# A two-layer vision tower on one core: blank products at the start, bulk loads issued later, new orders in the second MLP and the second attention

## The chip, the cores and the metric

The kernel runs on one NeuronCore of one Trainium2 chip. The metric is the device time of one execution in microseconds (us). Lower is better. The engines are named as the profile names them: PE multiplies matrices (PEld is its weight load), DVE and ACT work element by element, POOL is a third such engine, and SP issues most of the transfers. Each engine runs its own list of instructions in the order written, and semaphores tie the lists together.

## The reference

Sixteen images of 96x96x3 are cut into 36 patches each, so there are 576 tokens of 256 features. All arithmetic is float32.

```
h = patches(x) @ W_proj.T + b_proj + pos_emb
h = layernorm(h + attn0(h))     # 16 heads of 16, 4 key/value heads, rope, causal window of 128;
                                # its output goes through silu(o @ W1.T) @ W2.T  ("the first MLP")
h = layernorm(h + ffn0(h))      # ternary weights: r = relu(x @ fc.T + gate * x @ v.T @ b.T @ u.T); r*r @ proj.T
h = layernorm(h + attn1(h))     # 16 heads, rope, causal window of 128, then @ Wout
h = layernorm(h + moe(h))       # layernorm, router picks one of 8 experts, shared expert beside it
```

## The kernel before, in words

The 576 tokens are kept feature-major, 128 partitions by two chunks of 256 features, in two halves of 288 tokens (H = 0 and 1). Nearly every stage is written out once per half, and each engine's order is written by hand. There is no planner: what stands in the engine's block is what it runs.

The places that matter here, in the order of time:

- **Start.** SP issues the patches of the first half (three transfers), ACT issues the patch weights `wp0` to `wp5` and `qkv0`. PE's `embed(H, m, k)` (L1165) waits for `wp{k}` and the patches of step k. It does the whole first half (12 products), then two products of the second half; the rest of the second half is done in `second_half`, behind the first projections (L1192) and values (L1202) of the first attention. A float32 product is two instructions in the trace, so these 14 products are 28 rows there.
- **Bulk loads.** SP's list issues, behind the small tensors, `w_proj` and `w2` at once, then waits for the whole embedding (`embedded` 4), because `w1` and `w_fc` are put where the patches lay (`under(6, ...)`). Then come `w1`, `w_fc`, `qkv1`, `w_out`, the shared expert (into `sh`) and experts 0 and 1. Expert 2 waits for the second MLP's first products of both halves to be through (`down_done` 8), expert 3 for the end of the second attention.
- **First attention and first MLP.** PE alternates scores (L1230, L1239), transposes of the softmax weights (L1251), weighted values (L1268) and transposes of the heads (L1279), four sets of four images per layer. The first MLP's up products are L1363, its down products L1336; DVE makes the ternary weights of `w_fc` (L756 and on) and of `w_proj` in between.
- **Second MLP.** For each of 2 x 8 steps i, PE does `fc_part(i)` (four products, L1442) and `u_part(i)` (one product, L1448, which needs `t4` of that half). ACT then does a relu (L666) and a square (L669), POOL another square (L454), DVE the difference `square_low` (L973), and PE the two-part `down_part` (L1456). `t4` of a half comes from a chain: PE `low_rank(H)` (L1424), ACT `low_rank` (L653), PE `mixed(H)` (L1431), ACT `high_part` (L657), DVE `t_low` (L966). For H = 1 that chain is threaded into the steps of the first half: PE has `low_rank(1)` behind step 5 and `mixed(1)` behind step 6; ACT has both its parts behind steps 5 and 6. A wait for `t_lo_ready` 4 stands ahead of the first `down_part`.
- **The norm behind it.** `norm(n, H)` is, on DVE, the moments (L901 to L911), a wait for POOL's `rsqrt` (L437) and the normalization (L914). PE's `back` (L1352) turns the result feature-major again, and DVE's `feature_major` (L954) copies it into `hT`. Norm (1, 0) stands behind all 16 `square_low`. POOL's `rsqrt(2)` stands behind three memsets that prepare `v17` for the second attention (L458, L461).
- **Opening of the second attention.** PE does `projections(1, 0)` (L1192), the values of sets 0 and 1 (L1220), then `between()`, which is here `back(1, 1)`, and then `projections(1, 1)`. DVE's first rope (L780) stands behind `feature_major(1, 1)`.

## Time and profile before

| | us |
|---|---|
| three runs | 287.89, 289.69, 292.19 |
| median | 289.69 |
| the profiled execution | 287.07 |
| its span, first to last instruction | 285.3 (mean granted clock 0.972) |
| PE busy in the span | 249.1 (87%) |
| DVE, ACT, POOL busy | 149.5, 97.7, 43.2 |
| chain that ended last: PE, DVE, ACT | 70%, 13%, 8% |

The profile is one execution. "Granted clock" is the share of full TensorE speed in a stretch: 1.00 is 2.4 GHz and 0.50 is 1.2 GHz. In an answer of the timeline or of the chain the first number is the start in us from the span's start and the second the length in us; a bracket gives the idle time ahead of the group and what ended it. "issue" as the one that ended it means that no semaphore was waited for.

### The profile page before, as it was taken

What the parts mean: (1) busy time and instruction counts of PE and PEld (TensorE: products, weight loads), DVE (VectorE), ACT (ScalarE), POOL (GpSimd) and SP (SyncE); (2) the same over time, 40 slices, a digit from 0 to 9 for tenths busy, and PEclk for the clock granted to TensorE, in tenths of its full rate; (3) what the DMA queues carried; (4) which work ended last, traced back from release to release, by engine and by line L of the source; (5) the groups of instructions that cost most, each with busy time, mean ns of one, the idle gap of its engine ahead of it and who ended that gap; (6) DMA issues with size and microseconds to landing.
All of it is one profiled execution on the core that took longest, in us unless ns stands there. A gap on an engine that the chain in (4) does not pass through costs nothing.

```text
span 285.3 us, 5740 instructions
## 1 busy us (share of the span) xinstructions
PE 249.1 (87%) x2336; PEld 176.7 (62%) x2336; DVE 149.5 (52%) x328; ACT 97.7 (34%) x215; POOL 43.2 (15%) x65
## 2 busy tenths in 40 slices
PE   3999878999999997979997799889988999999840
PEld 2776757777778765976656678668752443443630
DVE  0147837956595476465498665766532111122065
ACT  1152743444300866712547362114211223322100
POOL 8000000010001044541000000320700111111201
PEclk9999969999999999997999999999999999999996
DMA  7945990000000000029400000896251010000132
GB/s 236 367 193 222 420 439 29 2 5 0 2 0 0 0 2 0 0 52 415 198 2 2 2 3 2 320 352 141 61 138 35 0 39 18 21 18 18 39 83 83
DMA packets 10346, 28.25 MB, mean 99 GB/s; under 512 B 2065, under 2 KB 7697, under 8 KB 8657
## 3 DMA queue, kind: packets, MB, share of 16 engines
q1 hardware_dynamic: 8640, 24.87, 24.0%
q0 software_dynamic: 672, 1.64, 1.8%
q10 hardware_dynamic: 1008, 1.38, 1.4%
q8 instruction: 19, 0.31, 0.4%
q14 instruction: 7, 0.05, 0.1%
HBM read 24.60 MB, written 3.28 MB: 98 GB/s over the span
## 4 chain that ended last, share of the span: by engine, by line
PE 70%; DVE 13%; ACT 8%; issue 5%; POOL 1%; DMA 1%; POOLq 0%; DVEq 0%
PE ps L1598 10%; PE ps L1336 7%; PE ps L1363 6%; PE ps L1192 6%; PE ps L1621 4%; PE ps L1165 4%; PE ps L1251 4%; PE ps L1528 4%; PE ps L1521 3%; PE ps L1268 3%; PE ps L1442 2%; PE ps L1220 2%; ACT late L559 2%; PE ps L1239 2%; PE ps L1611 2%
## 5 line engine op out<-in xcount | busy, mean ns | idle before, releaser
L1598 PE MATMUL ps<-ex,soft 128*64 x64 | 30.4, 599 | 1.3 <-ACT soft L703 1.3
L1600 PE MATMUL ps<-ex,soft 128*64 128x512 f32 x64 | 30.4, 599 | 0.0
L1122 DVE SCALAR_TENSOR_TENSOR big<-big,ps 128x512 f32<-128x512 f32 x8 | 5.5, 686 | 36.4 <-ACT big L710 36.4
L1251 PE MATMUL ps<-cst,soft 128*128 128x128 f32 x128 | 18.4, 288 | 1.6 <-ACT soft L551 0.8
L1268 PE MATMUL ps<-ex,late 128*64 128x34 f32 x512 | 17.0, 226 | 2.4 <-issue 1.4
L1165 PE MATMUL ps<-ex 128*128 128x288 f32 x48 | 14.9, 478 | 4.5 <-DMA ex<-in_patches 4.5
L1268 PEld LDWEIGHTS ps<-ex,late 128*64 128x64 f32 x512 | 16.0, 139 | 4.1 <-issue 2.4
L559 ACT ACTIVATE late<-ps 128x288 f32<-128x288 f32 x32 | 13.1, 410 | 13.5 <-PE ps L1251 13.0
L1251 PEld LDWEIGHTS ps<-cst,soft 128*128 128x128 f32 x128 | 14.4, 145 | 4.7 <-ACT late L559 2.4
L1363 PE MATMUL ps<-oT,ex 128*128 128x288 f32 x64 | 16.2, 409 | 0.9 <-ACT oT L564 0.5
L1521 PE MATMUL ps<-hT,sh 128*128 128x288 f32 x64 | 16.4, 409 | 0.2 <-DVE big L1022 0.2
L1598 PEld LDWEIGHTS ps<-ex,soft 128*64 128x64 f32 x64 | 8.0, 136 | 13.4 <-issue 12.6
L1621 PE MATMUL ps<-ex,oT 128*64 x64 | 15.5, 384 | 0.8 <-ACT oT L719 0.8
L817 DVE TENSOR_REDUCE small<-ps 128x32 f32<-128x1152 f32 x8 | 10.9, 1357 | 9.8 <-PE ps L1239 9.7
L1336 PE MATMUL ps<-big,w_sb 128*128 128x288 f32 x64 | 15.8, 406 | 0.0
L504 POOL DMA_INDIRECT routed<-big,yidx x8 | 7.7, 962 | 53.8 <-ACT big L728 53.8
L1165 PEld LDWEIGHTS ps<-ex 128*128 128x128 f32 x48 | 10.7, 228 | 7.8 <-DMA ex<-in_w_patch 4.4
L1623 PE MATMUL ps<-ex,oT 128*64 128x256 f32 x64 | 15.5, 385 | 0.0
L1363 PEld LDWEIGHTS ps<-oT,ex 128*128 128x128 f32 x64 | 11.9, 190 | 4.3 <-ACT oT L564 0.7
L1336 PEld LDWEIGHTS ps<-big,w_sb 128*128 128x128 f32 x64 | 12.1, 190 | 3.3
L1521 PEld LDWEIGHTS ps<-hT,sh 128*128 128x128 f32 x64 | 11.8, 190 | 3.6 <-issue 0.7
L454 POOL TENSOR_TENSOR ex<-late 128x288 f32<-128x288 f32 x16 | 11.5, 719 | 11.0 <-ACT late L666 11.0
(196 smaller groups left out, 500.3 us busy)
## 6 DMA issues: line engine op xcount, KB each, us to landing
ex<-in_experts SPq DMA_DIRECT2D x8, 1536.0 KB, 11.7
ex<-in_patches SPq DMA_DIRECT2D x6, 288.0 KB, 6.0
sh<-in_shared SPq DMA_DIRECT2D x1, 1536.0 KB, 12.5
slot_in<-late SPq DMA_DIRECT2D x8, 128.5 KB, 14.4
soft<-slot_in SPq DMA_DIRECT2D x8, 128.5 KB, 2.6
ex<-in_w_proj SPq DMA_DIRECT2D x1, 1024.0 KB, 7.0
w_sb<-in_w SPq DMA_DIRECT2D x1, 1024.0 KB, 8.9
ex<-in_w SPq DMA_DIRECT2D x1, 1024.0 KB, 4.8
```

Source lines behind the costliest of these rows:

```text
L559: nc.scalar.activation(pT[:, 4 * r:4 * r + 4, :, :], src, ACT.Copy).then_inc(ring_free, 1)
L1165: last = mm(ps[:, 4 + 2 * H + m, 0:HALF], wp_sb[:, k, m * P:(m + 1) * P], pat_sb[:, k, cols(H)], start=(k == 0), stop=(k == PC - 1))
L1192: last = mm(ps[:, raw_bank(n, i), 0:HALF], w[:, k, i * P:(i + 1) * P], hT[:, k, cols(H)], start=(k == 0), stop=(k == DC - 1))
L1251: last = tr(into[:, j * P:(j + 1) * P], soft[:, n % 2, 2 * t:2 * t + 2, :].rearrange("p a b -> p (a b)"), ident)
L1268: last = mm(ps[64 * q:64 * q + 64, 6 + r, h * (HD + 1):(h + 2) * (HD + 1)], pflat[:, at:at + 64], v17[:, q, 2 * s + r, h:h + 2, :], start= ...
L1336: last = mm(ps[:, model(n, H) + m, 0:HALF], w[:, k, m * P:(m + 1) * P], src[:, k, cols(H)], start=(k == 0), stop=(k == depth - 1))
L1363: last = mm(ps[:, i % 4, 0:HALF], w1_sb[:, k, m * P:(m + 1) * P], oT[:, k, cols(H)], start=(k == 0), stop=(k == DC - 1))
L1521: last = mm(ps[:, up_bank(i, g), 0:HALF], sh[:, at + k * INNER + m * P:at + k * INNER + (m + 1) * P], hT[:, k, cols(H)], start=(k == 0), s ...
L1598: mm(into[0:PART, :], xsT[:, s % 2, k, 0:PART], ex[:, bass.ds(expert[s] * EW + begin, INNER)], start=(k == 0), stop=(k == DC - 1))
L1600: last = mm(into[PART:SLOT, :], xsT[:, s % 2, k, PART:SLOT], ex[:, s * EW + begin:s * EW + begin + INNER], start=(k == 0), stop=(k == DC - 1))
L1621: mm(bank(6)[0:PART, 0:D], hmT[:, s % 2, k, 0:PART], ex[:, bass.ds(expert[s] * EW + begin, D)], start=(k == 0), stop=(k == IC - 1))
L1623: last = mm(bank(6)[PART:SLOT, 0:D], hmT[:, s % 2, k, PART:SLOT], ex[:, s * EW + begin:s * EW + begin + D], start=(k == 0), stop=(k == IC ...
```

## The change

- **Blank products.** DVE first clears a small bf16 tile, `blank`, and PE multiplies it with itself eight times (128x512) into bank 0, ahead of the first embedding product. Bank 0 is written anew later.
- **Bulk loads.** `w_fc` goes into `sh` and `w1` into the place of `fcT`, so neither waits for the embedding: these two are now issued at the start, in the place of `w_proj` and `w2`. Then SP waits for the end of the first attention's values (`o_done` 4) and issues `w2`, `w_proj`, `qkv1`, `w_out` and experts 0 and 1. The shared expert, whose place `w_fc` now uses, waits for the fourth transposition of the ternary weights.
- **Second MLP.** PE's `low_rank(1)` moves from behind step 5 to behind step 4; ACT's `low_rank(1)` from behind step 5 to behind step 2, its `high_part(1)` from behind step 6 to behind step 5. The wait for `t_lo_ready` 4 ahead of `down_part(0, 0)` goes (each `u_part` of the second half still has it).
- **Norm (1, 0).** It is cut in two: the moments stand ahead of the last `square_low`, the normalization behind it. POOL's `rsqrt(2)` moves ahead of the memsets of `v17`.
- **Opening of the second attention.** `between()` moves ahead of the values of sets 0 and 1.

```diff
-        w1_sb = under(6, 0, DC, HID)
-        fc_nat = under(6, DC * HID, HC, D)
+        fc_nat = sh[:, 0:HC * D].rearrange("p (a b) -> p a b", a=HC)
...
+        w1_sb = nc.alloc_sbuf_tensor_at("w1_sb", [P, DC, HID], F32, offset=next_place())
         fcT = sb("fcT", [P, DC, HID], F32R)
...
+        blank = nc.alloc_sbuf_tensor_at("blank", [P, 512], BF16, offset=next_place() + 4 * 3840)
...
# SP
+            sp.dma_start(fc_nat, w_fc).then_inc(L["fc"], 16)
+            sp.dma_start(w1_sb[:], w1).then_inc(L["w1"], 16)
+            sp.wait_ge(o_done, SETS)
+            sp.dma_start(w2_sb[:], w2).then_inc(L["w2"], 16)
             sp.dma_start(proj_nat, w_proj).then_inc(L["proj"], 16)
-            sp.dma_start(w2_sb[:], w2).then_inc(L["w2"], 16)
-            sp.wait_ge(embedded, 4)
-            sp.dma_start(w1_sb, w1).then_inc(L["w1"], 16)
-            sp.dma_start(fc_nat, w_fc).then_inc(L["fc"], 16)
             sp.dma_start(qkv1_sb[:], qkv1).then_inc(L["qkv1"], 16)
             sp.dma_start(wo_sb[:], w_out).then_inc(L["wo"], 16)
-            sp.dma_start(sh[:], shared).then_inc(L["shared"], 16)
-            for e in (0, 1, 2, 6, 7, 3, 4, 5):
+            for e in (0, 1, None, 2, 6, 7, 3, 4, 5):
+                if e is None:
+                    sp.wait_ge(tern_done, 4)
+                    sp.dma_start(sh[:], shared).then_inc(L["shared"], 16)
+                    continue
...
# POOL
+            rsqrt(2)
             pool.wait_ge(up_done, 4 * HC)
             pool.wait_ge(mid_ready, 4 * HC)
             nc.gpsimd.memset(vflat[:, 0:512], 0.0).then_inc(v_again, 1)
...
-            for n in range(2, 4):
-                rsqrt(n)
+            rsqrt(3)
...
# ACT, in the second MLP
+                if i == 2:
+                    low_rank(1)
                 if i == 5:
-                    low_rank(1)
-                if i == 6:
                     high_part(1)
...
# DVE
+            V.memset(blank[:], 0.0).then_inc(blank_zero, 1)
             dve.wait_ge(L["bias"], 32)
...
+                if i == 2 * HC - 1:
+                    norm_start(1, 0)
                 square_low(i)
-            norm(1, 0)
+            norm_end(1, 0)
...
# PE
+            def keep_warm(n, into):
+
+                for j in range(n):
+                    mm(bank(into), blank[:, 0:P], blank[:], start=True, stop=True)
+
+            pe.wait_ge(blank_zero, 1)
+            keep_warm(8, 0)
             for k in range(PC):
...
                 projections(layer, 0, w, stage)
+                if layer == 0:
+                    grouped_values(qkv0_sb, 0)
+                between()
                 if layer:
                     set_values(0)
                     set_values(1)
-                else:
-                    grouped_values(qkv0_sb, 0)
-                between()
-                if layer:
                     projections(1, 1, w, stage)
...
-                if i == 5:
+                if i == 4:
                     low_rank(1)
                 if i == 6:
                     mixed(1)
-            pe.wait_ge(t_lo_ready, 4)
             down_part(0, 0)
```

The changed kernel has other line numbers: L1442 is L1462 there, L1448 is L1468, L1424 is L1444, L1192 is L1213, L1220 is L1241, L1352 is L1372, L1345 is L1365, L973 is L985, L901 to L914 are L907 to L920 and L895 is L901.

PE before, in the second MLP, from the end of step 4 to `low_rank(1)` (the row with `v_sb`; `x_hi` and `x_lo` rows are `fc_part`, rows with `uT` are `u_part`):

```order
L1448 MATMUL ps<-t_52,uT 128x288
L1442 MATMUL ps<-x_hi,fcT 128x288
L1442 MATMUL ps<-x_lo,fcT 128x288
L1442 MATMUL ps<-x_hi,fcT 128x288
L1442 MATMUL ps<-x_lo,fcT 128x288
L1448 MATMUL ps<-t_52,uT 128x288
L1424 MATMUL ps<-hT,v_sb 16x288 x2
```

And PE in the changed kernel, from the same `u_part` of step 4:

```order
L1468 MATMUL ps<-t_53,uT 128x288
L1444 MATMUL ps<-hT,v_sb 16x288 x2
L1462 MATMUL ps<-x_hi,fcT 128x288
L1462 MATMUL ps<-x_lo,fcT 128x288
L1462 MATMUL ps<-x_hi,fcT 128x288
L1462 MATMUL ps<-x_lo,fcT 128x288
L1468 MATMUL ps<-t_53,uT 128x288
```

`low_rank(1)` now stands one step, five products, earlier.

DVE before, at the end of the second MLP (`r_lo` is `square_low`, the rows with `BN` are the moments, `tm` is the normalized half):

```order
L895 SCALAR_TENSOR_TENSOR xT<-ps,small,hT 128x288 x2
L973 TENSOR_TENSOR r_lo<-ex,r_hi 128x288 x3
L901 BN_STATS small<-ps 96x6 x3
L904 BN_AGGR small<-small 96x2 x3
L911 TENSOR_SCALAR small<-small 96x3
L914 TENSOR_SCALAR tm<-ps,small 96x256 x3
```

DVE there in the changed kernel:

```order
L901 SCALAR_TENSOR_TENSOR xT<-ps,small,hT 128x288 x2
L985 TENSOR_TENSOR r_lo<-ex,r_hi 128x288 x2
L907 BN_STATS small<-ps 96x6 x3
L910 BN_AGGR small<-small 96x2 x3
L917 TENSOR_SCALAR small<-small 96x3
L985 TENSOR_TENSOR r_lo<-ex,r_hi 128x288
L920 TENSOR_SCALAR tm<-ps,small 96x256 x3
```

The last `square_low` now stands between the moments and the normalization.

PE before, at the opening of the second attention (`hT,qkv_sb` are projections, `qkv_sb,hT` values, `tm` is `back`):

```order
L1345 MATMUL ps<-cst,xT 96x128 x6
L1192 MATMUL ps<-hT,qkv_sb 128x288 x8
L1220 MATMUL ps<-qkv_sb,hT 36x256 x16
L1352 MATMUL ps<-cst,tm 128x96 x6
L1192 MATMUL ps<-hT,qkv_sb 128x288 x8
L1220 MATMUL ps<-qkv_sb,hT 36x256 x8
```

PE there in the changed kernel:

```order
L1365 MATMUL ps<-cst,xT 96x128 x6
L1213 MATMUL ps<-hT,qkv_sb 128x288 x8
L1372 MATMUL ps<-cst,tm 128x96 x6
L1241 MATMUL ps<-qkv_sb,hT 36x256 x16
L1213 MATMUL ps<-hT,qkv_sb 128x288 x8
L1241 MATMUL ps<-qkv_sb,hT 36x256 x8
```

`back(1, 1)` now stands ahead of the sixteen value products of sets 0 and 1.

## Rows read from the trace of the kernel before

**Rows 1.** Windows: stretch, PE, PEld, DVE, ACT, POOL busy, granted clock, DMA, GB/s.

```profile
37.40:44.10 6.70, 5.58 (x88) 4.04 (x90) 1.75 (x3) 1.85 (x5) 0.00 (x0) 0.50 0.89 377
129.75:132.95 3.20, 3.20 (x8) 2.17 (x8) 2.17 (x9) 0.41 (x1) 1.00 (x3) 0.50 0.99 415
92.00:98.00 6.00, 5.66 (x53) 5.38 (x51) 2.66 (x8) 4.79 (x11) 0.00 (x0) 1.00 0.00 0
```

**Rows 2.** Timeline of PE at the start.

```profile
4.45 9.80 PE L1165 MATMUL ps<-ex 128*128 128x288 f32 x28 [4.45 <-DMA ex<-in_patches]
6.50 2.13 PE L1165 MATMUL ps<-ex 128*128 128x288 f32 x4
10.70 1.62 PE L1165 MATMUL ps<-ex 128*128 128x288 f32 x6
```

**Rows 3.** Timeline: bf16 products at half clock, and SP's first issues.

```profile
0.73 1.48 SPq L368 DMA_DIRECT2D ex<-in_patches  x3
...
40.41 1.12 PE L1230 MATMUL ps<-mask_bf 128*128 128x288 bf16 x4 [1.12 <-ACT ex L571]
```

**Rows 4.** Timeline of PE: the stalled products, the last values, first down products.

```profile
45.53 1.48 PE L1268 MATMUL ps<-ex,late 128*64 128x34 f32 x45 [0.85 <-issue]
...
60.47 2.06 PE L1268 MATMUL ps<-ex,late 128*64 128x34 f32 x64 [0.50 <-ACT late L559]
...
75.80 11.80 PE L1336 MATMUL ps<-big,w_sb 128*128 128x288 f32 x48
```

**Rows 5.** DMA issues of 20 to 50 us: KB each, us to landing.

```profile
ex<-in_experts SPq DMA_DIRECT2D x2, 1536.0 KB, 17.2
...
ex<-in_w SPq DMA_DIRECT2D x1, 1024.0 KB, 4.8
ex<-in_w_fc SPq DMA_DIRECT2D x1, 1024.0 KB, 6.9
```

**Rows 6.** Timeline of PE, ACT and DVE in the second MLP.

```profile
105.67 1.14 PE L1424 MATMUL ps<-hT,v_sb 128*16 128x288 f32 x4
106.01 0.48 ACT L666 ACTIVATE late<-ps,small 128x288 f32<-128x288 f32 x1
108.61 0.38 ACT L653 ACTIVATE oT<-ps 16x288 f32<-16x288 f32 x1
109.14 0.72 PE L1431 MATMUL ps<-oT,ex 16*128 16x288 f32 x2 [1.47 <-ACT oT L653]
109.89 0.41 ACT L657 ACTIVATE t<-ps 128x288 fp32r<-128x288 f32 x1
110.33 0.95 DVE L966 TENSOR_TENSOR t<-ps,t 32x288 fp32r<-32x288 f32 x2 [1.92 <-ACT t L657]
113.03 0.30 PE L1448 MATMUL ps<-t,uT 128*128 128x288 f32 x1
```

**Rows 7.** Timeline of POOL, DVE and PE around norm (1, 0).

```profile
123.01 0.46 DVE L973 TENSOR_TENSOR r_lo<-ex,r_hi 128x288 fp32r<-128x288 f32 x1 [0.63 <-POOL ex L454]
125.14 0.84 POOL L437 TENSOR_TENSOR small<-small 96x3 f32<-96x3 f32 x1 [0.67 <-POOL ex L461]
126.02 1.44 DVE L914 TENSOR_SCALAR tm<-ps,small 96x256 f32<-96x256 f32 x3 [1.01 <-POOL small L437]
127.52 0.72 PE L1352 MATMUL ps<-cst,tm 96*128 96x96 f32 x6 [1.42 <-DVE tm L914]
```

**Rows 8.** Timeline of PE and DVE at the opening of the second attention.

```profile
129.19 5.80 PE L1192 MATMUL ps<-hT,qkv_sb 128*128 128x288 f32 x16
...
131.86 1.44 DVE L914 TENSOR_SCALAR tm<-ps,small 96x256 f32<-96x256 f32 x3 [0.96 <-POOL small L437]
...
134.93 3.68 PE L1220 MATMUL ps<-qkv_sb,hT 128*36 128x256 f32 x32
139.04 0.82 DVE L954 COPY hT<-ps 128x288 f32<-128x288 f32 x2 [5.73 <-PE ps L1352]
139.92 4.15 PE L1192 MATMUL ps<-hT,qkv_sb 128*128 128x288 f32 x16 [0.67 <-DVE hT L954]
```

More of the change, by code:

```diff
@@ L269, in program @@
         mask_ready = sem("mask_ready")
+        blank_zero = sem("blank_zero")
         sh_act = sem("sh_act")
@@ L918, in rows_of, with norm_start @@
                 return ps[0:TILE, model(n, H) + t // 2, (t % 2) * D:(t % 2) * D + D]
-            def norm(n, H):
+            def norm_start(n, H):
                 dve.wait_ge(tm_done, 2 * n + H + 1)
@@ L924, in norm, with norm_end @@
                 moments(lambda t: rows_of(n, H, t), 2 * n + H)
+            def norm_end(n, H):
                 dve.wait_ge(rstd_ready, 2 * n + H + 1)
@@ L928, in norm @@
                 last.then_inc(tm_ready, 1)
+            def norm(n, H):
+                norm_start(n, H)
+                norm_end(n, H)
             def moments_twice(H):
```

## The prediction

> **What bounds the kernel now.** I read the chain that ended last first: PE holds 70% of it, DVE 13%, ACT 8%. So a microsecond counts where PE waits, or where it runs at half clock. Next I looked for the granted clock in the windows. It stands at 1.00 but for two stretches, 37.4 to 44.1 and 129.75 to 132.95, with 0.50, that is 1.2 GHz [rows 1]. A third slow stretch shows only in the timeline of PE: at 6.50 four products run over 2.13 us, at 10.70 six run over 1.62 [rows 2]. With 0.41 us for one at speed, the starts lie (1.62 - 0.41) / 5 = 0.24 us apart late, and 0.48 early. 28 products whose last starts at 4.45 + 9.80 - 0.41 = 13.84 have 27 gaps; 12 of 0.48 and 15 of 0.24 fill that time. So the first 12 run at half clock, and the clock rises 12 x 0.48 = 5.75 us after the first product. Last come PE's waits in the timeline: 1.47 us at 109.1 [rows 6], 1.42 at 127.5 [rows 7], 0.67 at 139.9 [rows 8], and 0.85 at 45.5 for which no semaphore is named [rows 4].
>
> **Blank products.** They remove nothing; they put work ahead of 4.45, where PE is idle. The memset of 512 columns costs DVE at most 512/288 of a 0.41 us copy [rows 8], 0.73, from about 0.73 on, when the first transfer is issued [rows 3]. DVE has nothing else to do then. PE starts at 1.45 at the latest. A bf16 product of 288 columns at half clock takes 1.12 / 4 = 0.28 us at most [rows 3], and half an f32 product's 0.48 at least; for 512 columns that is 0.43 to 0.50, and for eight 3.4 to 4.0. The image's first product then starts at 4.85 to 5.45, not 4.45. I take 4.85. If the clock again rises 5.75 us after the first work, that is at 7.2: five gaps of 0.48 and 22 of 0.24 put the last start at 4.85 + 7.7 = 12.57, where it was 13.84. **Gain 1.27.** Bounds: full clock from the first real product gives 4.85 + 27 x 0.24 = 11.4, a gain of 2.4; no effect on the clock loses the delay, 0.4 to 1.0. Data are not the next limit: PE waited for none of them after 4.45 though it took them in a row [rows 2].
>
> **Loads.** Six transfers leave 23 to 43 us and six start at the end of the first attention's values, 60.47 + 2.06 = 62.5 [rows 4]. What goes is the 0.85 us stall at 45.5, the only one of its kind on the chain; it came while or right after these loads ran, and the same products (L1268) at 60.47 run through in 2.06 us with no load beside them. **Gain 0.85**, bounds 0 (no link with the loads) and 0.85 (the chain holds no other). What is late next is `w2`, hidden by the first MLP. The transfer in the same place before, `w1` with six others behind it, landed 4.8 us after its issue, `w_fc` behind it 6.9 [rows 5]. So `w2` lands at 67.3 and `w_proj` near 69.4; PE wants `w2` at 75.8 [rows 4], DVE `w_proj` about then. That is some 8 us of cover; without it every microsecond is PE's. The shared expert and experts 2 on are wanted much later.
>
> **Second MLP.** Before, ACT does three relu-and-square pairs between 106.01 and 108.61, 0.87 each, and then `low_rank(1)`; PE's `mixed(1)` waits 1.47 for it, ACT's `high_part` follows at 109.89, DVE's `t_low` at 110.33, and the first `u_part` of the second half starts at 113.03 [rows 6]. Now PE's `low_rank(1)` stands one step earlier, 105.67 - 0.87 = 104.8, and ends by 105.95. ACT does its part when the square of step 2 ends, 106.1, for 0.4, then the three pairs until 106.5 + 2.6 = 109.1, then `high_part` until 109.5; `t_low` ends at 110.5. PE gets there by 110.2: `mixed(1)` at 107.3 without a wait, the last `fc_part` and `u_part` of this half to 108.6, two `down_part` to 109.7 (their wait for `t_lo_ready` is gone), one `fc_part`. So that `u_part` starts at 110.6, not 113.03. **Gain 2.4.** Bounds: 1.5 if only the named wait goes, 2.8 if ACT is quicker.
>
> **Norm.** The moments start when the last but one `square_low` ends, 0.63 us ahead of 123.01, at 122.4, not behind the last one; they take the 1.6 us that lie between the last one and POOL's 125.14 less its 0.1 us of handing over [rows 7]. POOL has no memsets ahead of its power and starts at 124.2; the normalization starts at 125.07, not 126.02, since the last `square_low` fits beside POOL. PE needs that one only for its last `down_part`, at about 125.6. **Gain 0.95**, bounds 0.5 and 1.4 (PE has other work until 126.1). The memsets of `v17` follow POOL's power; ACT wants them ten microseconds later.
>
> **Opening.** `back(1, 1)` ahead of the values puts DVE's copy (0.82) beside 3.68 us of value products; the 0.67 us wait goes [rows 8]. The added wait: `back` now needs the normalized half, ready at 131.86 + 1.44 = 133.30, and behind it on PE stand those value products. At full clock the projections end at 129.19 + 4.15 = 133.34, so there is no margin but no wait. **Gain 0.67**, bounds 0 and 0.95 (DVE's rope then starts over 3 us earlier and the scores can't wait for it).
>
> **Clock.** The second slow stretch follows PE's idle 1.42 us, of which 0.95 go. I take it as gone: 3.20 us at half clock give back 1.6, as L1192 shows itself with 5.80 there and 4.15 ten microseconds later [rows 8]. **Gain 1.65**, bounds 0 and 1.65. The first slow stretch lies among waits for ACT (1.12 us at 40.41 [rows 3]) that the change leaves; I take it as staying. Bounds: 0, and half of its 5.58 busy us, 2.8 [rows 1]. The Trainium skill, "TensorE: Matmul & The Clock Gate", Part 4 (PE-mode transpose), says that transposes do not count as PE work for the clock in the same way. By that, 1.5 us of transposes behind the shortened wait would still look idle, and the sum would be 1.65 less. The trace here leans against it: from 92 to 98 us PE does nothing but transposes and the clock stays at 1.00 [rows 1].
>
> **Sum.** 1.27 + 0.85 + 2.4 + 0.95 + 0.67 + 1.65 = 7.8 us. The profiled execution, 287.07, would be 279.3. The median of the runs, 289.69, is 2.6 above it; against it the forecast is 281.9.
>
> **Rivals.**
> The clock falls again at the second attention's opening, or in a new place. For it: it fell after a wait of 1.4 us at 127.5 and not after the 1.47 at 109.1, so more than the length of one wait decides. Against: little idle time is left there. 7.8 - 1.65 = 6.15, so 283.5.
> The blank products do not do what they say, because the clock does not count them. For it: nothing in this trace shows a rise ahead of real work. Then 7.8 - 1.27 - 0.4 = 6.1, so 283.6.
> Both slow stretches go, since all waits come at other moments. 7.8 + 2.8 = 10.6, so 279.1.
> ACT becomes the bound in the second MLP: 0.9 less, 282.8.
> Slower than before: `w2` lands late. If the six transfers share the engines instead of following one another, each lands with the last. Experts 0 and 1 took 17.2 us [rows 5]; the decision lies at 75.8 + 7.8 - 1.6 - 62.5 = 19.5 us, where PE's wait and a fall of the clock behind it (1.6) eat the gain. At 22 us PE waits 8.7, and the time is 289.69 - 7.8 + 8.7 + 1.6 = 292.2. Against: `w1` landed after 4.8 us with the same load behind it. The Trainium skill, "DMA: Bandwidth & Descriptors" (Queues, rings and completion order), warns that completion need not follow the order of issue within one queue; the three landings in rows 5 do follow it.
>
> **How the numbers follow.** Chances: the forecast 0.42, clock falls 0.22, both stretches gone 0.18, blanks idle 0.11, ACT 0.04, late `w2` 0.03. The range leaves out the last and the ends of the first: low 277.5 is both stretches gone with 1.2 more at the start (277.9, rounded outward); high 286.5 is the start losing 1.0, the clock falling and ACT binding: 281.9 + 2.3 + 1.65 + 0.9 = 286.75, rounded inward. About 2% is what a measurement of this kernel can tell, so the line is 283.9. The forecast and the case at 279.1 lie well under it; the two at 283.5 and 283.6 just under it, and count a little over half. That gives 0.74 faster, 0.24 within 2%, 0.02 slower.
>
> **What would show it.** Right: eight bf16 products end before 5.5 us and fewer than 8 of the image's products run 0.48 apart; no unnamed stall of the value products while the first attention runs; `mixed(1)` without a wait, and the next half's first `u_part` about 4 us behind it; under 0.6 us of idle time ahead of `back(1, 0)`; no idle time between values and projections of the second half; clock 1.00 from 125 to 150. Wrong: PE waiting in front of the first down products, waits for `t_low` over 1 us, or more stretches at 0.50 than before.

## The result, and the profile after

The changed kernel takes 276.27 us (median of 4 runs: 275.35, 275.68, 276.86, 278.96), the kernel before 289.49 beside it. The ratio is 0.955, with a 95% interval from 0.945 to 0.965. It is faster, and by 1.2 us more than the range allowed: the forecast was 281.9, with 277.5 as the low end. Runs over 1.5% above the fastest of their kernel count as slow and are left out of the ratios, medians and means given here (none of the changed kernel's, three of y1_blank_only's ten, five of the 50 of the kernel before). The profiled execution took 275.35 us, with a span of 273.5; before it was 287.07 and 285.3. The table below shows what was gained between fixed points of the program, read from the starts in the timelines of the two profiled executions.

| stretch, by PE's starts | before | after | gain | forecast |
|---|---|---|---|---|
| start to first projection (L1192 / L1213) | 14.09 | 11.62 | 2.47 | 1.27 |
| to the last values of the first attention (L1268 / L1289) | 46.38 | 43.16 | 3.22 | 0.85 |
| to the first down product (L1336 / L1356) | 15.33 | 15.33 | 0 | 0 |
| to `back(1, 0)` (L1352 / L1372), with the second MLP and its norm | 51.72 | 48.16 | 3.56 | 3.35 |
| to the first scores of the second attention (L1230 / L1251) | 18.70 | 16.10 | 2.60 | 2.32 |

The sum is 11.85; the spans differ by 11.8, so nothing behind these points moved. Two rows carry the miss: the first, and above all the second.

The windows of the kernel after, in the columns of [rows 1]: the stretch of the first attention where before stood at half clock, the one behind `back(1, 0)`, and one in the mixture of experts.

```profile
33.80:42.00 8.20, 6.67 (x156) 5.38 (x156) 4.19 (x7) 4.08 (x9) 0.00 (x0) 1.00 0.01 2
118.20:124.20 6.00, 5.69 (x29) 4.14 (x29) 4.59 (x15) 1.34 (x4) 1.00 (x3) 1.00 0.89 338
183.00:190.00 7.00, 6.76 (x41) 5.44 (x42) 4.84 (x24) 2.46 (x7) 1.34 (x2) 1.00 0.33 58
```

Both half-clock stretches of [rows 1] are gone, and so are the transfers that ran in the first of them (share 0.89 before, 0.01 now). The timeline of the kernel after, from the start to the first down product:

```profile
1.18 3.60 PE L1187 MATMUL ps<-blank 128*128 128x512 bf16 x8 [1.18 <-DVE blank L754]
4.62 7.15 PE L1179 MATMUL ps<-ex 128*128 128x288 f32 x28
...
33.80 2.22 PE L1272 MATMUL ps<-cst,soft 128*128 128x128 f32 x16 [1.52 <-ACT soft L556]
37.15 0.65 PE L1251 MATMUL ps<-mask_bf 128*128 128x288 bf16 x4 [1.12 <-ACT ex L576]
...
39.13 2.06 PE L1289 MATMUL ps<-ex,late 128*64 128x34 f32 x64
...
56.88 0.33 SPq L385 DMA_DIRECT2D w_sb<-in_w  x1
...
70.11 2.10 PE L1356 MATMUL ps<-big,w_sb 128*128 128x288 f32 x8
```

The image's 28 products take 7.15 us, against 9.80 in [rows 2]. The bracket at 37.15 shows the same wait of 1.12 us for ACT as [rows 3], but the four products behind it take 0.65, not 1.12. The values at 39.13 run through in 2.06, where [rows 4] has the stall of 0.85. `w2`, issued at 56.88, lands after 4.8 us (the row `w_sb` of the issues below), and the products at 70.11, which want it, wait for nothing.

The DMA issues of 50 to 75 us of the kernel after (KB each, us to landing):

```profile
ex<-in_experts SPq DMA_DIRECT2D x2, 1536.0 KB, 13.7
w_sb<-in_w SPq DMA_DIRECT2D x1, 1024.0 KB, 4.8
ex<-in_w_proj SPq DMA_DIRECT2D x1, 1024.0 KB, 6.9
```

The timeline of the second MLP, its norm and the opening, kernel after:

```profile
100.33 0.40 ACT L658 ACTIVATE oT<-ps 16x288 f32<-16x288 f32 x1
101.74 0.75 PE L1451 MATMUL ps<-oT,ex 16*128 16x288 f32 x2
103.22 0.39 ACT L662 ACTIVATE t<-ps 128x288 fp32r<-128x288 f32 x1
103.65 0.95 DVE L978 TENSOR_TENSOR t<-ps,t 32x288 fp32r<-32x288 f32 x2 [1.20 <-ACT t L662]
104.77 0.29 PE L1468 MATMUL ps<-t,uT 128*128 128x288 f32 x1
...
115.73 1.00 POOL L442 TENSOR_TENSOR small<-small 96x3 f32<-96x3 f32 x1 [1.10 <-DVE small L917]
118.27 0.71 PE L1372 MATMUL ps<-cst,tm 96*128 96x96 f32 x6 [0.43 <-DVE tm L920]
119.94 4.12 PE L1213 MATMUL ps<-hT,qkv_sb 128*128 128x288 f32 x16
...
128.41 4.15 PE L1213 MATMUL ps<-hT,qkv_sb 128*128 128x288 f32 x16
```

These answer to [rows 6 to 8]. `mixed(1)` (L1451) has no bracket: its wait of 1.47 is gone. `back(1, 0)` waits 0.43, not 1.42. The projections at 119.94 take 4.12, not 5.80, and those at 128.41 wait for nothing.

### The profile page after: what moved, and what is told of

Same layout as the page of the kernel before. It is cut to its first block, busy times and chain, and to the rows that moved or that the text cites. A ratio compares the mean times of both kernels' runs of the same rounds, so it can differ in the third digit from the quotient of the medians.

```text
span 273.5 us, 5756 instructions
## 1 busy us (share of the span) xinstructions
PE 245.0 (90%) x2344; PEld 173.2 (63%) x2344; DVE 149.6 (55%) x329; ACT 97.4 (36%) x215; POOL 43.7 (16%) x65
## 4 chain that ended last, share of the span: by engine, by line
PE 66%; DVE 16%; ACT 8%; issue 5%; POOL 3%; POOLq 0%; DVEq 0%; ACTq 0%
PE ps L1617 10%; PE ps L1356 7%; PE ps L1383 6%; PE ps L1640 5%; PE ps L1547 4%; PE ps L1272 4%; PE ps L1213 4%; PE ps L1540 4%; PE ps L1179 3%; PE ps L1289 2%; PE ps L1241 2%; DVE small L823 2%; ACT late L564 2%; DVE soft L831 2%; PE ps L1260 2%
## 5 line engine op out<-in xcount | busy, mean ns | idle before, releaser
L1272 PE MATMUL ps<-cst,soft 128*128 128x128 f32 x128 | 17.6, 279 | 2.3 <-ACT soft L556 1.5
L1289 PE MATMUL ps<-ex,late 128*64 128x34 f32 x512 | 16.5, 224 | 1.0 <-ACT late L564 1.0
L564 ACT ACTIVATE late<-ps 128x288 f32<-128x288 f32 x32 | 13.2, 412 | 11.3 <-PE ps L1272 10.8
L1272 PEld LDWEIGHTS ps<-cst,soft 128*128 128x128 f32 x128 | 13.7, 140 | 5.4 <-ACT late L564 2.4
L1289 PEld LDWEIGHTS ps<-ex,late 128*64 128x64 f32 x512 | 15.6, 138 | 2.3 <-ACT late L564 1.7
L1383 PE MATMUL ps<-oT,w_sb 128*128 128x288 f32 x64 | 16.2, 409 | 0.7 <-ACT oT L569 0.5
L1356 PE MATMUL ps<-big,w_sb 128*128 128x288 f32 x64 | 15.8, 406 | 0.0
L1383 PEld LDWEIGHTS ps<-oT,w_sb 128*128 128x128 f32 x64 | 11.9, 190 | 4.0 <-ACT oT L569 0.7
L1356 PEld LDWEIGHTS ps<-big,w_sb 128*128 128x128 f32 x64 | 12.1, 190 | 3.3
L1540 PEld LDWEIGHTS ps<-hT,sh 128*128 128x128 f32 x64 | 11.8, 190 | 3.6 <-issue 0.7
L459 POOL TENSOR_TENSOR ex<-late 128x288 f32<-128x288 f32 x16 | 11.8, 743 | 8.1 <-ACT late L671 7.3
L556 ACT ACTIVATE soft<-soft 128x576 f32<-128x576 f32 x16 | 10.4, 679 | 5.3 <-DVE soft L831 5.3
L1179 PE MATMUL ps<-ex 128*128 128x288 f32 x48 | 12.3, 412 | 0.0
## 6 DMA issues: line engine op xcount, KB each, us to landing
slot_in<-late SPq DMA_DIRECT2D x8, 128.5 KB, 13.7
```

The lines of the kernel that those rows point to most:

```text
L564: nc.scalar.activation(pT[:, 4 * r:4 * r + 4, :, :], src, ACT.Copy).then_inc(ring_free, 1)
L1179: last = mm(ps[:, 4 + 2 * H + m, 0:HALF], wp_sb[:, k, m * P:(m + 1) * P], pat_sb[:, k, cols(H)], start=(k == 0), stop=(k == PC - 1))
L1272: last = tr(into[:, j * P:(j + 1) * P], soft[:, n % 2, 2 * t:2 * t + 2, :].rearrange("p a b -> p (a b)"), ident)
L1289: last = mm(ps[64 * q:64 * q + 64, 6 + r, h * (HD + 1):(h + 2) * (HD + 1)], pflat[:, at:at + 64], v17[:, q, 2 * s + r, h:h + 2, :], start= ...
L1356: last = mm(ps[:, model(n, H) + m, 0:HALF], w[:, k, m * P:(m + 1) * P], src[:, k, cols(H)], start=(k == 0), stop=(k == depth - 1))
L1383: last = mm(ps[:, i % 4, 0:HALF], w1_sb[:, k, m * P:(m + 1) * P], oT[:, k, cols(H)], start=(k == 0), stop=(k == DC - 1))
```

## The experiments

The runs are told by the table's stretches, since each stretch comes out the same to 0.1 us whenever its code and its clock are the same. A whole run's time does not: the changed kernel's own 14 runs (over three series) lie between 275.35 and 278.96. "Start" is the first projection's start, "attention" from there to the last values of the first attention, "MLP" from the first down product to `back(1, 0)`, "opening" from there to the second attention's first scores, "experts" from the first router product to the shared expert's first down product (L1547 in the changed kernel). "changed", "a_again" and "a_third" are the same kernel; what the others are is said below, one by one. The stretches are those of the one profiled execution, the median is that of the kernel's runs.

| kernel | us (median) | start | attention | MLP | opening | experts |
|---|---|---|---|---|---|---|
| before | 289.49 | 14.09 | 46.38 | 51.72 | 18.70 | 24.13 |
| changed | 276.27 | 11.62 | 43.16 | 48.16 | 16.10 | 24.13 |
| a_again | 278.68 | 12.29 | 43.10 | 48.16 | 16.10 | 26.95 |
| a_third | 277.79 | 12.07 | 43.08 | 48.16 | 16.11 | 26.95 |
| x1_no_blank | 278.50 | 12.79 | 43.09 | 48.16 | 16.11 | 26.98 |
| x2_early_loads | 277.82 | 11.60 | 43.18 | 48.16 | 16.10 | 25.34 |
| x3_old_mlp | 281.55 | 11.79 | 43.17 | 50.71 | 16.11 | 26.95 |
| x4_old_opening | 277.53 | 11.97 | 43.08 | 48.15 | 17.03 | 24.12 |
| x5_old_loads | 279.37 | 11.83 | 45.55 | 48.13 | 16.11 | 26.97 |
| x7_wait | 281.85 | 11.90 | 47.76 | 48.14 | 16.12 | 26.96 |
| y1_blank_only | 284.72 | 11.71 | 45.35 | 52.79 | 17.02 | 25.33 |
| y2_loads_only | 283.63 | 13.58 | 43.19 | 53.23 | 17.09 | 25.34 |
| y3_old_norm | 278.86 | 12.41 | 43.10 | 49.14 | 16.05 | 24.11 |
| z2_fill_moe | 277.09 | 11.43 | 43.16 | 48.16 | 16.11 | 24.13 |
| z3_spread | 277.42 | 11.76 | 43.09 | 48.15 | 16.11 | 25.46 |
| z5_split | 275.21 | 12.45 | 43.09 | 48.14 | 16.11 | 23.50 |

**The blank products, taken out of the changed kernel.**

```diff
-            pe.wait_ge(blank_zero, 1)
-            keep_warm(8, 0)
```

> The changed kernel without its eight blank products (nothing of the reference is left out). Theory S, the cold products: the image's first product starts near 4.4 us again, ten or more of its products run 0.48 us apart, the first L1211-type projection comes 2.4 us later, and the rest of the kernel is as it was: 276.3 + 2.4 = 278.7 us. Theory P, the prediction's term: only 1.27 us, so 277.5. Theory B, the first slow stretch is gone because everything moved by 2.4 us: it comes back too, half clock for some 5 us between 35 and 47, 276.3 + 2.4 + 2.4 = 281.1.

Its timeline, PE's first row:

```profile
4.49 8.47 PE L1179 MATMUL ps<-ex 128*128 128x288 f32 x28 [4.49 <-DMA ex<-in_patches]
```

8.47 us is between the 7.15 with blank products and the 9.80 of [rows 2]. With starts 0.48 apart at half clock and 0.24 at speed, 28 products in 8.47 have (8.47 - 0.41 - 27 x 0.24) / 0.24 = 6.6 slow gaps; so the clock rose 3.2 us after the first product here and 5.75 after it before. (The granted clock of the windows reads 1.00 there; the slow start shows in the distances alone.) The lag differs between executions of the same start. Over the table, the three profiles without blank products begin the projections at 13.49 on average, the thirteen with them at 11.91: 1.6 us. The two groups do not overlap: 12.79 is the least without, 12.45 the most with them. That the median, 278.50, is near theory S is luck: this start is 1.17 later than the changed kernel's, near theory P's 1.27, and the profile has 2.8 us more in the experts, of which more below. Theory B is refuted in this profile: the slow stretch did not come back.

**The loads, put back into the changed kernel**, first without `w1` and `w_fc`, then with them.

```diff
# x2_early_loads
-            sp.wait_ge(o_done, SETS)
+            sp.wait_ge(embedded, 4)
             sp.dma_start(w2_sb[:], w2).then_inc(L["w2"], 16)
# x5_old_loads, SP as in the kernel before
+            sp.wait_ge(embedded, 4)
+            sp.dma_start(w1_sb, w1).then_inc(L["w1"], 16)
+            sp.dma_start(fc_nat, w_fc).then_inc(L["fc"], 16)
...
-            sp.wait_ge(o_done, SETS)
```

> The changed kernel with w2, w_proj, qkv1, w_out and experts 0 and 1 issued behind the embedding again, in the first attention. Theory A, the loads make the stall of the value products and with it the first slow stretch: a stall of 0.7 to 0.9 us without a named semaphore between 38 and 48, half clock for 4 to 6 us there, 276.3 + 0.85 + 2.4 = 279.6 us. Theory A1, the loads make the stall alone: 277.1, granted clock 1.00 from 15 to 60. Theory B, the loads do nothing to PE and the slow stretch depends on where PE's waits fall: 276.3, no stall over 0.3 us without a name.

> The changed kernel with all of the bulk loads at their old places and times (w1 and w_fc behind the embedding as well, so that the transfers run until about 43 us and not 37). Theory A, the loads stall PE's instructions, and a stall lets the clock fall: one or two unnamed stalls of 0.5 to 1.3 us between 30 and 43, then 3 to 6 us at half clock; 276.3 + 0.9 to 1.3 + 1.5 to 2.9 = 278.7 to 280.5 us. Theory A1, stalls alone: 277.2 to 277.6. Theory B, the slow stretch of before came from where PE's waits fell and not from the loads: 276.3, clock 1.00 from 15 to 60.

PE's timeline and the windows of x2_early_loads:

```profile
32.03 0.90 PE L1289 MATMUL ps<-ex,late 128*64 128x34 f32 x25 [0.50 <-issue]
33.79 2.23 PE L1272 MATMUL ps<-cst,soft 128*128 128x128 f32 x16 [0.87 <-ACT soft L556]
```

```profile
30.00:34.00 4.00, 2.64 (x81) 2.47 (x77) 3.29 (x6) 3.48 (x6) 0.00 (x0) 1.00 1.03 435
38.00:46.00 8.00, 7.57 (x219) 6.13 (x198) 7.18 (x10) 3.41 (x8) 0.00 (x0) 1.00 0.02 5
```

A stall with no semaphore stands at 32.03, in the middle of the values, while the DMA engines are full (1.03). It costs nothing, because the wait for ACT behind it shrinks: 0.87, not 1.52. By 38 the transfers are over (0.02), and the values near 39 run through. No theory is met in full: there is a stall, as A and A1 said, but no time lost in the stretch (43.18), as B said. PE's timeline and the windows of x5_old_loads, where the transfers go on to 41:

```profile
32.43 0.90 PE L1286 MATMUL ps<-ex,late 128*64 128x34 f32 x25 [0.75 <-issue]
33.94 2.22 PE L1269 MATMUL ps<-cst,soft 128*128 128x128 f32 x16 [0.61 <-ACT soft L553]
...
41.38 1.71 PE L1286 MATMUL ps<-ex,late 128*64 128x34 f32 x53 [1.57 <-issue]
43.03 1.14 PE L1248 MATMUL ps<-mask_bf 128*128 128x288 bf16 x4
```

```profile
39.00:42.00 3.00, 1.43 (x38) 1.15 (x35) 2.58 (x3) 1.43 (x3) 0.00 (x0) 1.00 0.72 296
42.00:45.00 3.00, 3.00 (x103) 2.32 (x102) 1.82 (x3) 0.33 (x1) 0.00 (x0) 0.68 0.04 14
45.00:48.00 3.00, 3.00 (x41) 2.35 (x26) 2.90 (x5) 1.22 (x3) 0.00 (x0) 0.75 0.00 0
```

Now there are two stalls. The second, 1.57 us, has no wait to hide in, and the clock falls right behind it (0.68 and 0.75 from 42 to 48; 1.14 for the mask products, which take 0.65 at speed). The stretch is 45.55 long, 2.4 more than without loads: 1.57 of stall and 0.9 of slow clock. Theory A holds in kind.

**One part alone, in the kernel before**: the blank products (y1) and the loads (y2), each as in the change.

> The kernel before with the eight blank products alone. Theory S (what the traces with and without them show so far: the image's 28 products take 7.25 us with them, 8.47 to 9.80 without): 1.2 to 2.5 us faster than before, 286.3 to 287.6 against 288.8 us. Theory B, the first slow stretch goes whenever the work is moved in time, whatever the loads do: none at half clock between 30 and 50 us, and 3.5 us or more faster, under 285.3. Theory A, that stretch belongs to the loads, which stay here: it is there, 4 to 7 us at half clock between 33 and 46.

> The kernel before with the new places and times of the bulk loads alone. Theory A, the loads in the first attention make the unnamed stall and with it the first slow stretch: neither is there, 288.8 - 0.85 - 2.4 = 285.5 us. Theory A1, the loads make the stall alone, and it is hidden behind a wait for ACT more often than not: no stall, a slow stretch may be there, 288.0 to 288.8. Theory B as for the blank products alone: nothing moves in time ahead of that stretch, so it is there at 37 to 44 us: 288 or more.

The ratios to before are 0.984 (0.979 to 0.988) and 0.980 (0.974 to 0.986). PE's timeline of y1_blank_only, and then its window:

```profile
32.13 0.90 PE L1274 MATMUL ps<-ex,late 128*64 128x34 f32 x25 [0.50 <-issue]
...
41.04 2.16 PE L1274 MATMUL ps<-ex,late 128*64 128x34 f32 x53 [1.30 <-issue]
```

```profile
42.00:45.00 3.00, 3.00 (x83) 2.29 (x84) 1.72 (x3) 0.26 (x1) 0.00 (x0) 0.51 0.04 14
```

With the old loads the two stalls and the slow stretch are there, at another moment than in before; with the new ones (y2) there is neither, and the stretch takes 43.19. So the loads were worth 2.2 to 3.3 us of this stretch (45.35, 45.55 and 46.38 against 43.1), not 0.85. Behind it nothing was changed in either kernel, yet the opening is shorter than before in both (17.02 and 17.09 against 18.70), and the MLP is longer (52.79 and 53.23 against 51.72): there the clock fell behind the wait of `mixed(1)`, as y2's window shows, and not behind `back(1, 0)`, where PE waited 1.41 us in both:

```profile
108.00:111.00 3.00, 3.00 (x16) 3.00 (x15) 1.64 (x4) 0.27 (x2) 0.58 (x1) 0.52 0.00 0
```

**Where the stalls stand.** The rows above already say that it is not the product that matters: 17 and 45 products are left of the set behind the two stalls of before, 25 and 53 in x5 and y1, eight more, as many as the blank products. Counted in the traces, each stall of the values in before, x2, x5 and y1 has 705 or 961 of PE's records ahead of it (weight loads and the sequencer's waits included), the same two places in its list, 256 apart. The DMA queue that the profile calls "instruction" moved 19 packets in all of before, 16 KB each, for PE's 4903 records: one for 258. Its line in the page of before, and in the DMA view of 43.00 to 43.10:

```profile
q8 instruction: 19, 0.31, 0.4%
...
q8 instruction: 1, 0.02, 63.8%
```

63.8% of 16 engines for 0.1 us is one packet of 1.02 us; it ended at 44.08, and the stall ended at 45.53. All seven of these stalls end 1.36 to 1.61 us after such a packet. In the twelve profiles without these loads the packet ended 2.8 to 9.2 us before the same record was reached, and there is no stall. So what PE lacked there was, by these times, its next instructions, whose transfer came late among the bulk loads. That is read from traces; no run moved those packets alone.

**A pause without loads.** POOL clears the blank tile four times, and the values of set 1 wait for it.

```diff
+            pool.wait_ge(ring_full, ring[("o", 0)] + 1)
+            for j in range(4):
+                nc.gpsimd.memset(blank[:], 0.0).then_inc(pause, 1)
+                pool.wait_ge(pause, j + 1)
...
+                if n == 1:
+                    pe.wait_ge(pause, 4)
```

> The changed kernel with a pause of PE in the place of the stall: POOL clears the blank tile four times when the first heads are through, and the values of set 1 wait for it; no transfer runs then. An estimate from POOL's memsets of 0.15 to 0.32 us with about 0.1 between: 1.0 to 1.6 us of idle time near 39 us. Theory A, an idle PE lets the clock fall and the loads act through it alone: half clock for 3 to 6 us behind it, as in x5_old_loads, 278.7 + 1.3 + 1.5 to 2.9 = 281 to 283 us beside 278.7 for the changed kernel on that chip (276.3 on another: 278.9 to 280.5). Rival, the loads lower the clock in a way of their own: the pause costs its length alone, clock 1.00 until 60 us, 277.3 to 277.9 on the first count.

PE's timeline and the windows of x7_wait:

```profile
41.98 3.64 PE L1296 MATMUL ps<-ex,late 128*64 128x34 f32 x64 [2.49 <-POOL blank L448]
```

```profile
42.00:45.00 3.00, 3.00 (x58) 3.00 (x59) 0.00 (x0) 0.47 (x1) 0.00 (x0) 0.50 0.02 5
45.00:48.00 3.00, 3.00 (x81) 2.10 (x80) 2.31 (x3) 0.00 (x0) 0.00 (x0) 0.50 0.00 0
```

The pause came out longer than meant, 2.49 us, and the clock fell to 0.50 behind it with the DMA engines idle (0.02, 0.00). The stretch grew by 47.76 - 43.10 = 4.66: 2.49 of pause and some 2.2 of slow clock. So idle time of PE is enough, if it is this long (one profile). Whether a pause of 1.3 to 1.6 us, as long as the stalls, would have done it without transfers was not tried.

**The other three parts, each undone in the changed kernel**: the second MLP's order, the opening, the norm.

```diff
# x3_old_mlp, and on ACT behind steps 5 and 6 again
-                if i == 4:
+                if i == 5:
                     low_rank(1)
...
+            pe.wait_ge(t_lo_ready, 4)
             down_part(0, 0)
# x4_old_opening
-                between()
                 if layer:
                     set_values(0)
                     set_values(1)
+                between()
# y3_old_norm
-            norm_end(1, 0)
+            norm(1, 0)
# and on POOL rsqrt(2) behind the memsets of v17 again
```

> The changed kernel with the second MLP's order of before (low_rank(1) on PE behind step 5, on ACT behind steps 5 and 6, and the wait for t_lo_ready ahead of the first down product). Theory P: mixed(1) waits 1.4 us for ACT again and the second half's first u_part comes 2.4 to 2.6 us later; 276.3 + 2.5 = 278.8 us. Rival: that wait is in part covered by the later chain of DVE and ACT, and less than 1.2 us is lost: under 277.5. Rival with the clock: the long wait makes it fall near 105 to 112, which it did not before: over 280.

> The changed kernel with back(1, 1) behind the values of sets 0 and 1 again. Theory P: PE waits 0.6 to 0.7 us between those values and the projections of the second half, and the scores of the second layer wait 0.3 us more for the later rope: 276.3 + 0.6 to 0.95 = 276.9 to 277.3 us. Rival: the wait lets the clock fall, half clock for 3 us behind it: 278.5 to 279. Rival: the rope had time anyway and nothing is lost, 276.3.

> The changed kernel with the norm (1, 0) in one piece again and POOL's rsqrt(2) behind the memsets of v17. Theory P: PE waits 1.4 us ahead of back(1, 0) instead of 0.43, and the clock stays up: 276.3 + 0.95 = 277.3 us. Rival: the longer wait brings the second slow stretch back, half clock for 3 us behind it: 276.3 + 0.95 + 1.65 = 278.9. Rival: no loss, 276.3, because the later chain waits for something else.

PE's timeline, one fence for each of the three in this order:

```profile
103.62 0.72 PE L1451 MATMUL ps<-oT,ex 16*128 16x288 f32 x2 [1.45 <-ACT oT L658]
```

```profile
129.24 4.15 PE L1213 MATMUL ps<-hT,qkv_sb 128*128 128x288 f32 x16 [0.67 <-DVE hT L966]
```

```profile
119.98 0.71 PE L1370 MATMUL ps<-cst,tm 96*128 96x96 f32 x6 [1.41 <-DVE tm L920]
120.83 0.86 PE L1363 MATMUL ps<-cst,xT 128*96 128x128 f32 x6
121.65 4.12 PE L1211 MATMUL ps<-hT,qkv_sb 128*128 128x288 f32 x16
```

The waits return where they stood, and the table's stretches grow by 50.71 - 48.16 = 2.55, 17.03 - 16.11 = 0.92 and 49.14 - 48.16 = 0.98 us. In y3 the 1.41 us of waiting are back and the projections behind it still run at speed (4.12). That holds for the profiled executions. Two of x3's four runs (282.28 and 282.39, mean granted clock 0.968) are 1.5 us longer than its profiled one (280.81, 0.974), and two of y3's (280.75 and 280.85, 0.968 and 0.969) are 1.0 longer than its profiled one (276.97) with the 2.8 us told next. They have no profile, so the rivals in which the wait brings a fall of the clock are not ruled out for them; the changed kernel has no run under 0.974.

**Where the changed kernel's own spread comes from.** Half clock stands in nine of the fourteen profiles above z3_spread in the table in the mixture of experts, behind router and one-hot products of 8 to 48 columns: for 7 us in six and for less than 4 in three. Three edits: five blank products in the waits there (z2); the third step of the shared expert's up products ahead of the one-hot products (z3); the second step cut around the router products, and half of the row transposes behind the one-hot products (z5).

```diff
# z2_fill_moe
+            keep_warm(4, 5)
             pe.wait_ge(xn_ready, 2)
...
+            keep_warm(1, 5)
             pe.wait_ge(ohot_ready, 1)
# z3_spread
             rows_back(1)
+            shared_up(2)
# z5_split
-            shared_up(1)
+            shared_up(1, 0)
             route(1)
+            shared_up(1, 1)
             rows_back(0)
-            rows_back(1)
             pe.wait_ge(ohot_ready, 1)
...
+            rows_back(1)
             rows_back(2)
```

> The changed kernel with five more blank products in the mixture of experts: four while PE waits for the normalized second half, one while it waits for the one-hot table. Idea: in three of five profiles half clock stands at 183 to 192 us, behind that wait of 1.07 us and behind narrow products; work in the waits keeps the clock up. If so, granted clock 1.00 there and a median near the fastest runs of the changed kernel, 275.4 us, with no run over 277.5. Rival: the fall comes from something else and the blanks are only extra work: 276.3 to 276.8 with the same spread.

> The changed kernel with the third step of the shared expert's up products (eight rows of 288 columns, 2.1 us) ahead of the wait for the one-hot table, where PE has only products of 8 to 48 columns and transposes for 5 us. Idea: the fall of the clock at 183 to 192, in five of nine profiles, comes from that narrow stretch; broken in two it does not fall, and the median goes to the fastest runs of the changed kernel, 275.2, with no run over 276.9. Rival: the routing chain behind the one-hot table comes up to 1.8 us later and PE waits for the gathered rows: 276 to 278. Rival: the fall does not depend on it: 276.3 with the same spread.

> The changed kernel itself, once more, for its spread and a second trace. If the falls of the clock differ from run to run, its times lie again between 275.3 and 279 and go with the mean granted clock, and the falls in the profile are not where the first profile has them; if they are fixed by the program, the profile has half clock only behind 267 us and the times agree within 0.3%.

> The changed kernel with the second step of the shared expert's up products cut in two around the second half's router products, and the second pair of rows_back behind the one-hot products. Idea: the narrow stretch ahead of the fall at 183 is broken in two, as in z3_spread, which kept the clock at 1.00 there in its profile, but the one-hot table comes no later, so DVE's chain behind it costs nothing: 274.9 to 275.5 us, no run over 277. Rival: the narrow stretch that is left, 1.4 to 3 us, is enough for the fall: the same as the changed kernel in this call. Rival: ACT's rows of the later pair come late for the gather: 276 to 277.

> The changed kernel itself as the measure for the other two. Its times so far lie in two groups, 275.4 to 276.9 and 278.5 to 279.0; the upper one has the fall at 183 to 191 us, in the one profile taken there. Expected: times in both groups or in one of them, none between 277.2 and 278.3.

PE's timeline and the window of a_third, then those of z5_split:

```profile
182.39 1.76 PE L1578 MATMUL ps<-small,cst 96*128 96x8 f32 x12 [0.34 <-DVE small L1068]
...
184.33 1.73 PE L1582 MATMUL ps<-small,cst 96*96 96x40 f32 x10
```

```profile
183.00:190.00 7.00, 7.00 (x32) 6.11 (x32) 3.89 (x21) 2.39 (x7) 0.15 (x1) 0.53 0.38 66
```

```profile
180.75 1.22 PE L1542 MATMUL ps<-hT,sh 128*128 128x288 f32 x4
...
183.68 0.98 PE L1584 MATMUL ps<-small,cst 96*96 96x40 f32 x10
```

```profile
183.00:190.00 7.00, 7.00 (x45) 5.94 (x45) 4.92 (x24) 2.59 (x7) 1.25 (x2) 1.00 0.40 73
```

The ten counting products take 1.73 us in a_third and 0.98 in z5, and the clock is 0.53 against 1.00. In the table's last column the fall costs 26.95 - 24.13 = 2.8 us, or 1.2 where it is short. The changed kernel's times have steps of about that size: of a_third's six runs one took 275.88, two 276.84 and 277.16, three 278.41 to 278.73. z2 did not help: two of its six runs are at 278.6. z3 kept the clock in its profile but made DVE's routing chain late, and PE waited for it:

```profile
190.54 0.72 PE L1540 MATMUL ps<-hT,sh 128*128 128x288 f32 x2 [2.18 <-DVE big L1036]
```

z5 kept the clock and the chain in its profile. All its six runs lie between 274.67 and 275.57, on the chip where the changed kernel's six had a median of 277.79; its ratio to before is 0.951 (0.947 to 0.954), the changed kernel's there 0.959 (0.954 to 0.963). It is faster than both. What exactly keeps the clock up is not separated: z5 puts wide products among the narrow ones, and with them the wait of 0.34 us ahead of the one-hot products is gone. Against that wait as the cause stands z2, which filled it with a blank product and still has the two runs at 278.6 (mean granted clock 0.974, not profiled).

## Why the prediction was wrong, point by point

- **The step that failed: the first slow stretch, "I take it as staying", at 0 of a bound of 2.8.** Half clock was absent from the first attention in all twelve profiles without the pause and without all the old loads, and it is there in all three with them, though only in before as early as 37.4. The sum put it among "waits for ACT ... that the change leaves". The waits are indeed left, 1.52 and 1.12 us, and the clock stays at 1.00 through them. So the loads were worth 3.22 us in the profiled pair where 0.85 was booked. The stall of 0.85 itself was read rightly as theirs. But it was called "the only one of its kind": before has a second, of 0.54 us at 34.72, off the chain because the next wait for ACT absorbs it, and it stands just ahead of the slow stretch. It was not read. PE's timeline of the kernel before has it here:

```profile
34.72 0.66 PE L1268 MATMUL ps<-ex,late 128*64 128x34 f32 x17 [0.54 <-issue]
36.20 3.09 PE L1251 MATMUL ps<-cst,soft 128*128 128x128 f32 x16 [0.82 <-ACT soft L551]
```

  The wait of 0.82 is what the stall and the slower values around it left of 1.52, and the transposes at 36.20 run into the fall (3.09, at speed 2.22). Had it been read, loads, stalls and slow stretch could have been one item of up to 3.6, and the rival with both stretches gone, at 279.1, the forecast.
- **The start was sized 1.27 and measured 2.47 in the profiled pair.** The working carried the lag of 5.75 us over to the blank products; it was 5.75 in the one execution looked at, 3.2 in x1. The average over sixteen profiles, 1.6, is near the forecast; the pair took a slow start beside a quick one. The mechanism was right: in all sixteen the distances halve 3 to 6 us after PE's first product, blank or not, so the blank products bring the rise forward by about their lead, 4.45 - 1.18 = 3.3 us; products that run at full clock instead of half for that long save half of it, 1.6.
- **The second MLP, 2.4, norm 0.95 and opening 0.67 were right.** Measured are 2.57 (the first `u_part` at 104.77, 8.26 earlier, of which 5.69 had been gained by then), 0.99, and 0.92; x3, y3 and x4 give 2.55, 0.98 and 0.92 by themselves. The 0.25 more at the opening is the earlier rope, which stood in the bound of 0.95.
- **The clock behind `back(1, 0)`, 1.65, came out as 1.68 in part by luck.** It was argued from the shorter wait. With the whole wait of 1.41 back, the profiles of y1, y2 and y3 keep the clock there; two of them lose it at `mixed(1)` instead. What the shorter waits take away is a chance, and the profile of before happened to have the fall there. The rule that transposes do not count as PE work for the clock (the Trainium skill, "TensorE: Matmul & The Clock Gate", Part 4, PE-mode transpose) was left out of the sum, and the runs do not bear it out: in y3 a wait of 1.41 us and 1.7 us of transposes follow one another, and the projections behind them run at speed, while in before the same pair was followed by a fall.
- **Late `w2` did not come.** The landings follow the order of issue, 4.8, 6.9 and 13.7 us. The warning of the Trainium skill, "DMA: Bandwidth & Descriptors" (Queues, rings and completion order), that completion need not follow it did not bite on this queue.
- **The frame.** The forecast set the gain of one execution on the median. The profiled execution of before was one of its fastest, so the medians of the result differ by 13.2 us and the pair by 11.7. The 276.27 in turn is low for the changed kernel: its 14 runs have a mean of 277.7 and the 45 of before a mean of 289.3, 11.7 apart, as the pair is. At 277.7 the time would lie just inside the range, so how far the miss went is in part the luck of four runs; the first slow stretch at nothing was a wrong term all the same. The fall in the mixture of experts, worth up to 2.8 us, was in no row of before and in no range.

Still open: what lowered the clock at 37.4 in before itself. The idle time just ahead of it, 0.54 + 0.82, is less than the 1.52 in after, where it did not fall (the wait of 1.12 comes behind the fall in before); x2 had the same idle pattern, 0.50 + 0.87, with transfers running, and did not fall either.

## What to carry to other kernels

Read every idle gap that no semaphore explains together with what the DMA engines do at that moment, also gaps that a later wait hides, and with the packets of the instruction queue; then ask what the clock does in the next microseconds, and price both as one item. Compare stretches between fixed points of the program, not whole times: here they repeat to 0.1 us, and the rest is whether the clock fell in a known place. Where PE has microseconds of narrow products or waits, put wide work that is due anyway among them, as z5 does, but not ahead of a product that another engine's chain hangs on.

## What the runs showed of the hardware

- With the clock at 1.00 ahead of it, the same wait lets the clock fall in some executions and not in others: 1.41 to 1.42 us ahead of `back(1, 0)` in one of four profiles (before, y1, y2, y3), 1.45 to 1.47 ahead of `mixed(1)` in two of four (before, x3, y1, y2). Waits up to 1.53 us in the first attention were followed by no fall in any profile without all the old loads or a pause.
- A long wait is not needed for it: in a_third the clock is at 0.53 from 183 to 190, with PE busy for 7.00 of 7.00 us, behind products of 8 to 48 columns; the waits ahead of it are 0.34 us at 182.39 and, five us earlier, 1.06. Wide products among those (z5) go with 1.00 there in its profile, and in all six runs if their even times are taken as the sign.
- At the start the distances of the products halved 5.75 us after the first in one execution (before) and 3.2 in another (x1); the granted clock of the windows reads 1.00 throughout.
- Bulk transfers at 290 to 440 GB/s go with stalls of 0.5 to 1.6 us in PE's small products with no semaphore in the row, in four of four profiles (before, x2, x5, y1); without such transfers the same products stalled in none of twelve. All seven stalls stand at two places 256 records apart in PE's list and end 1.4 to 1.6 us after a 16 KB packet of the instruction queue.
